# Mixing of two heads in one product of 64 columns

### Which function is being tuned?

```python
# per image: 16 tokens; 16 heads of 16 features
q, k = rope(q), rope(k)
e = jnp.exp(q @ k.T / 4.0)              # per head, 16 x 16
y = (e @ v) / e.sum(-1, keepdims=True)  # the mixing, and its scaling
x = layernorm(x1 + y @ w_out.T) + x     # projection and what follows
```

### What does the change do?

Each pair of heads is mixed by one product of 64 columns, from plain values and the exponentials of both heads: the upper 32 columns hold what the second head's weights make of both heads' values, the lower 32 the first's. Each row of the result is right in one of the two halves. ScalarE now makes two copies of the turned reciprocals, one with the odd head's rows zero and one with the even's; VectorE multiplies all 64 columns by them and then adds the two halves. The values are copied from PSUM in one piece in place of two, and the zeroing of `vz` at the start is gone. What waits for the mixed values to be read out of PSUM now waits for the multiplication (`mix_read`); the projection waits for the addition (`y_ready`). The lists of jobs are the same.

```diff
-        vz = sb("vz", [P, TPH, 2, D])
+        v_sb = sb("v_sb", [P, TPH, D])
+        mixed_sb = sb("mixed_sb", [P, 4, DK, 2, 32])
...
-        rden_t = sb("rden_t", [P, DK, P])
+        rden_t = sb("rden_t", [P, 4, DK, 2, 32])
...
                 if place[job] >= RING:
                     pe.wait_ge(exped, count_before("scores", job))
-                    pe.wait_ge(y_ready, count_before("mix", job))
+                    pe.wait_ge(mix_read, count_before("mix", job))
...
                     for c in range(DK):
-                        for y in range(2):
-                            for i in range(4):
-                                d = c * P + 32 * i
-                                for j in range(4):
-                                    rows = slice(32 * j, 32 * j + 32)
-                                    col = c * 64 + y * 32
-                                    last = nc.tensor.matmul(scores[32 * i:32 * i + 32, j, 256 + c * 32:288 + c * 32],
-                                                            vz[rows, at % TPH, y, d:d + 32],
-                                                            e_sb[rows, i, 0, col:col + 32],
-                                                            start=(y == 0), stop=(y == 1))
+                        for i in range(4):
+                            d = c * P + 32 * i
+                            for j in range(4):
+                                rows = slice(32 * j, 32 * j + 32)
+                                last = nc.tensor.matmul(scores[32 * i:32 * i + 32, j, 256 + c * 64:320 + c * 64],
+                                                        v_sb[rows, at % TPH, d:d + 32],
+                                                        e_sb[rows, i, 0, c * 64:c * 64 + 64], start=True, stop=True)
                     last.then_inc(mixed, 1)
...
-                    for y in range(2):
-                        own = [a.rearrange("p (g y n) -> p g y n", y=2, n=DH)[:, :, y]
-                               for a in (vz[:, at % TPH, y], bank(job)[:, 0:D])]
-                        last = nc.scalar.copy(*own)
-                    last.then_inc(freed(job), 1)
+                    nc.scalar.copy(v_sb[:, at % TPH], bank(job)[:, 0:D]).then_inc(freed(job), 1)
...
                     act_eng.wait_ge(turned_den, at + 1)
-                    nc.scalar.copy(rden_t[:], scores[:, 0:DK, 384:512]).then_inc(rden_t_ready, 1)
+                    turned = scores[:, 0:DK, 384:512].rearrange("p c (j q) -> p c j q", q=32)
+                    for y, own in ((0, even), (1, odd)):
+                        last = nc.scalar.activation(rden_t[:, :, :, y].rearrange("p j c q -> p c j q"), turned, ACT.Copy,
+                                                    scale=own)
+                    last.then_inc(rden_t_ready, 1)
...
-            nc.gpsimd.memset(vz[:], 0.0).then_inc(v_zeroed, 1)
...
-                    nc.vector.tensor_tensor(yt[:, at % 2].rearrange("p c (j q) -> p c j q", q=32),
-                                            scores[:, :, 256:320].rearrange("p j (c q) -> p c j q", q=32),
-                                            rden_t[:].rearrange("p c (j q) -> p c j q", q=32),
-                                            ALU.mult).then_inc(y_ready, 1)
+                    nc.vector.tensor_tensor(mixed_sb[:].rearrange("p j c y q -> p j (c y q)"), scores[:, :, 256:384],
+                                            rden_t[:].rearrange("p j c y q -> p j (c y q)"), ALU.mult)\
+                        .then_inc(mix_read, 1)
+                    dve.wait_ge(mix_read, at + 1)
+                    nc.vector.tensor_tensor(yt[:, at % 2].rearrange("p c (j q) -> p c j q", q=32), mixed_sb[:, :, :, 0],
+                                            mixed_sb[:, :, :, 1], ALU.add).then_inc(y_ready, 1)
```

More of the change, by code:

```diff
@@ L309, in build @@
         rden_t_ready = sem("rden_t_ready")
-        beta_ready, v_zeroed = sem("beta_ready"), sem("v_zeroed")
+        beta_ready, mix_read = sem("beta_ready"), sem("mix_read")
         lsub_ready, ex_ready = sem("lsub_ready"), sem("ex_ready")
@@ L448, in gate_up @@
                     pe.wait_ge(free[RING + src], total[RING + src])
-                    pe.wait_ge(y_ready, NT)
+                    pe.wait_ge(mix_read, NT)
                 for c in range(DK):
@@ L556, in _ @@
                     else:
-                        pe.wait_ge(y_ready, at)
+                        pe.wait_ge(mix_read, at)
                     for i in range(4):
@@ L668, in _ @@
                     arrived(act_eng, job)
-                    if at == 0:
-                        act_eng.wait_ge(v_zeroed, 1)
                     if at >= TPH:
                         act_eng.wait_ge(mixed, at - TPH + 1)
-                    for y in range(2):
-                        own = [a.rearrange("p (g y n) -> p g y n", y=2, n=DH)[:, :, y]
-                               for a in (vz[:, at % TPH, y], bank(job)[:, 0:D])]
-                        last = nc.scalar.copy(*own)
-                    last.then_inc(freed(job), 1)
+                    nc.scalar.copy(v_sb[:, at % TPH], bank(job)[:, 0:D]).then_inc(freed(job), 1)
                 elif kind == "scores":
@@ L862, in _ @@
                     dve.wait_ge(rden_t_ready, at + 1)
-                    nc.vector.tensor_tensor(yt[:, at % 2].rearrange("p c (j q) -> p c j q", q=32),
-                                            scores[:, :, 256:320].rearrange("p j (c q) -> p c j q", q=32),
-                                            rden_t[:].rearrange("p c (j q) -> p c j q", q=32),
-                                            ALU.mult).then_inc(y_ready, 1)
+                    nc.vector.tensor_tensor(mixed_sb[:].rearrange("p j c y q -> p j (c y q)"), scores[:, :, 256:384],
+                                            rden_t[:].rearrange("p j c y q -> p j (c y q)"), ALU.mult)\
+                        .then_inc(mix_read, 1)
+                    dve.wait_ge(mix_read, at + 1)
+                    nc.vector.tensor_tensor(yt[:, at % 2].rearrange("p c (j q) -> p j c q", q=32), mixed_sb[:, :, :, 0],
+                                            mixed_sb[:, :, :, 1], ALU.add).then_inc(y_ready, 1)
                 elif kind == "proj":
```

### Where does the old version spend its time?

How to read it: one execution, slowest core, us unless ns; L and a number is a source line. 1 busy time by engine, 2 the same in 40 slices (tenths; PEclk the granted TensorE clock), 3 DMA queues, 4 the chain that set the end, 5 groups by cost and what they waited for, 6 DMA issues and landing times.

```text
span 394.4 us, 9473 instructions
## 1 busy us (share of the span) xinstructions
PE 369.0 (94%) x3932; PEld 315.5 (80%) x3932; DVE 243.4 (62%) x470; ACT 145.5 (37%) x255; POOL 209.9 (53%) x196
## 2 busy tenths in 40 slices
PE   4998697689988999999999999999999999999996
PEld 3887576567766888888988888888988888888885
DVE  0568457865978586586566554655647557465564
ACT  1115314325556341633343433423424423433221
POOL 2578534956774173544666356546545654662321
PEclk9999969959988999999999999999999999999999
DMA  7830100113210006020122201202310000000011
GB/s 233 312 118 31 57 3 3 30 32 83 84 57 2 3 0 215 16 65 27 43 67 54 55 28 55 70 10 55 79 29 1 2 0 2 0 2 0 1 51 58
DMA packets 10863, 20.04 MB, mean 51 GB/s; under 512 B 1338, under 2 KB 3140, under 8 KB 10820
## 3 DMA queue, kind: packets, MB, share of 16 engines
q1 hardware_dynamic: 10820, 19.43, 15.9%
HBM read 18.38 MB, written 1.05 MB: 49 GB/s over the span
## 4 chain that ended last, share of the span: by engine, by line
PE 84%; DVE 5%; POOL 3%; issue 3%; ACT 2%; DMA 1%; DVEq 0%; SPq 0%; ACTq 0%
PE bank L428 10%; PE bank L429 9%; PE bank L430 9%; PE scores L428 6%; PE scores L429 6%; PE scores L430 6%; PE bank L508 5%; PE bank L461 5%; PE bank L463 5%; PE bank L462 5%; PE scores L462 3%; PE scores L461 3%; PE scores L463 3%; PE scores L568 3%; PE scores L583 2%
## 5 line engine op out<-in xcount | busy, mean ns | idle before, releaser
L787 POOL TENSOR_TENSOR halves<-first,halves 128x512 fp32r<-128x512 f32 x63 | 83.1, 1320 | 122.5 <-ACT halves L716 108.7
L710 ACT ACTIVATE first<-first 128x512 f32<-128x512 f32 x64 | 40.5, 633 | 133.9 <-DVE first L941 133.8
L428 PE MATMUL bank<-xh,whi 128*128 128x512 f32 x160 | 64.4, 403 | 0.1
L941 DVE TENSOR_SCALAR first<-bank,bias 128x512 f32<-128x512 f32 x40 | 30.0, 749 | 55.4 <-PE bank L430 55.4
L429 PE MATMUL bank<-xl,whi 128*128 128x512 f32 x160 | 63.2, 395 | 0.0
L777 POOL TENSOR_TENSOR wlo<-raw,whi 128x512 fp32r<-128x512 f32 x48 | 62.8, 1313 | 0.0
L430 PE MATMUL bank<-xh,wlo 128*128 128x512 f32 x160 | 62.8, 392 | 0.0
L954 DVE SCALAR_TENSOR_TENSOR first<-first 128x512 f32<-128x512 f32 x64 | 48.7, 761 | 2.4 <-POOL halves L787 2.3
L716 ACT CAST halves<-first 128x512 fp32r<-128x512 f32 x64 | 39.6, 619 | 26.0 <-PE bank L463 16.3
L461 PE MATMUL bank<-whi,halves 128*128 128x256 f32 x152 | 43.7, 287 | 0.3 <-POOL halves L787 0.3
L462 PE MATMUL bank<-wlo,halves 128*128 128x256 f32 x152 | 43.4, 286 | 0.0
(11 more groups left out here) (147 smaller groups left out, 728.5 us busy)
## 6 DMA issues: line engine op xcount, KB each, us to landing
raw<-in_wffn SPq DMA_DIRECT2D x40, 256.0 KB, 2.7
raw<-in_x SPq DMA_DIRECT2D x8, 384.0 KB, 5.0
raw<-in_wffn SPq DMA_DIRECT2D x8, 260.0 KB, 2.7
out<-h SPq DMA_DIRECT2D x8, 128.0 KB, 1.8
second<-in_wtok SPq DMA_DIRECT2D x2, 384.0 KB, 4.8
raw<-in_wqkv SPq DMA_DIRECT2D x1, 768.0 KB, 7.8
wo<-in_wo SPq DMA_DIRECT2D x1, 256.0 KB
pos<-in_pos SPq DMA_DIRECT2D x1, 128.0 KB, 6.2
```

The costliest lines, as they stand in the source:

```text
L428: nc.tensor.matmul(dst, wh, xhi, start=first, stop=False)
L710: nc.scalar.activation(swish[:, at % 2], gate[:, at % 2], ACT.Silu, scale=ALPHA)\
L787: nc.gpsimd.tensor_tensor(al[:, at % 4], act[:, at % 2], ah[:, at % 4].bitcast(F32), ALU.subtract).then_inc(al_ready, 1)
L941: nc.vector.tensor_scalar(gate[:, at % 2], gate_ps[buffer_of(at)], bias[e % 2][:, at % IC:at % IC + 1], LIMIT, ALU.add, ALU.min).then_inc( ...
```

### How fast was the old version?

| | |
|---|---|
| median of 3 runs | 392.21 us (391.07 to 396.57) |
| profiled execution | 396.21 us, span 394.4 us |
| granted TensorE clock, mean | 0.968 |
| PE busy | 369.0 us (94%), 3932 instructions |
| DVE busy | 243.4 us (62%), 470 instructions |
| ACT busy | 145.5 us (37%), 255 instructions |
| POOL busy | 209.9 us (53%), 196 instructions |
| chain that ended last | PE 84%, DVE 5%, POOL 3%, issue 3%, ACT 2% |

### What was predicted before the run?

TensorE was taken to work through the attention stage's tiles in order, pausing only for other engines. Shorter mixing and issue pauses against the longer path summed to +0.4 us, nearly cancelling: 392.6 us, range 388.0 to 397.0.

### Faster or slower?

The kernel now needs 2.2% more time.

The changed kernel took 402.84 us (median of 4 runs, 401.44 to 405.77) against 393.25 us of the kernel before (4 runs): a ratio of 1.0217, with a 95% interval of 1.0169 to 1.0265 (the two medians alone give 1.0244). Run again later beside other kernels it was at 1.0193 (1.0105 to 1.0281). It is slower by about 2%, clear of noise; on which side of 2% it lies the intervals leave open. Every ratio compares fast runs alone (a run more than 1.5% above the fastest of its kernel is left out), so it is not always that of the medians printed beside it.

A forecast was written before the change was run, and what follows sets the result against it.

The forecast's parts named there:

- The step that failed: Attention stage, tiles 5 to 7: other products fill the gap, and the 0.5 us saved is largely kept, -1.5 us.
- the forecast for the tiles: Attention stage: +1.8 us in tiles 0, 1, 3, +1.4 in 2, 4, -1.5 in 5 to 7, -1.3 issue pauses; sum +0.4.
- The saving: TensorE's mixing in the attention stage: half the instructions removed, an estimated 0.7 us against 1.22, 0.5 us per tile.
- issue pauses: TensorE's 2.7 us of pauses in front of the mixing may halve too, another 1.3 us saved.
- The length of the path: Behind the transposes: 0.37 us ScalarE's second pass, 0.26 wider multiplication, 0.42 addition; with the handover about 1.1 us longer.
- The addition: VectorE's new step behind the multiplication: adds 256 elements, some 0.42 us more per tile.
- VectorE's multiplication on the chain in tiles 2 and 4: Attention stage, tiles 2 and 4: VectorE is behind and its multiplication lies on the chain, +0.7 us each, +1.4.
- The other side: Strongest way to a slower kernel: no tile keeps its saving, each pays 1.1 us in full, TensorE's longer pauses included; 401 us.

### Why was the prediction wrong?

The forecast was 392.6 us, no change; measured were 402.84 us, slower by about 2%. The main cause: behind the transposes of every tile the path to the projection became longer by 1.0 to 1.7 us, 10.0 us over eight tiles, and TensorE waited for it, 12.3 us for `yt` against 3.9. With the products of 64 columns kept and the path short again (one copy by ScalarE, one multiplication of 256 elements, no addition) TensorE waited 3.9 us for `yt` again, and the kernel was 1.0% faster than before; with the long path, 2.2% slower.

- **The step that failed: that in tiles 5 to 7 other products fill the gap behind the mixing, so that the saving is kept there (-1.5 us).** They had filled the old gap and had nothing left over. In tile 6 of the kernel before `yt` was done 0.15 us ahead of the projection, which began without a wait, and 0.15 us is the handover alone (in tile 1, where TensorE did wait, 58.47 to 58.62); in tiles 5 and 7 it was 0.35 and 0.31 us. A path longer by a microsecond comes out nearly in full there: 1.70, 0.96 and 1.03 us were added, 3.7 in all where none was forecast. With the 1.3 us saved ahead of the transposes these three tiles lost 2.4 us where 1.5 were to be gained. That is 3.9 of the 5.4 us by which the forecast for the tiles missed (+0.4 against 10.0 - 4.3 = +5.8). The slack could be read from the trace of the kernel before, and wasn't.
- **The saving came out right in sum, in part by luck.** The forecast was 0.5 us per tile from half as many mixing instructions, in six tiles, and 1.3 us of issue pauses: 4.3 us. Mixing to transposes became shorter by 4.3 us in the traces, but otherwise spread: the mixing fell from 1.29 to 0.85 us per tile at the full clock, the pauses in front of it from 2.7 to 0.6 us in all, and tile 3, which was to save 0.5, lost 0.55, as TensorE was earlier there and waited 2.7 us for the denominators (1.2 before).
- **The length of the path was nearly right.** The forecast was 0.37 for ScalarE's second pass, 0.26 for the wider multiplication and 0.42 for the addition, 1.1 us with the handover. The two passes took 0.84 us in place of one of 0.37, so 0.47 more; the other two terms came out within 0.01 us where GpSimd was not beside the addition. In tiles 0, 1, 2, 6 and 7 the way from transposes to projection grew by 0.96 to 1.20 us.
- **The addition was mis-sized in three tiles.** It was priced at 0.42 us. In tiles 3, 4 and 5 it took 0.97, 0.85 and 1.31 us, 1.9 us more in sum, each time with a GpSimd instruction running beside it (last section). With the addition left out the kernel was level with the one before (ratio 1.0018), without ScalarE's second pass 1.0% slower.
- **The tiles were told apart wrongly.** The forecast put VectorE's multiplication on the chain in tiles 2 and 4, at 0.7 us each, by the chain's row at 103.74 us; that row is tile 5's. In tile 4 of the kernel before VectorE stood idle for 2.25 us ahead of its multiplication, so it was not behind there. Behind the transposes tiles 2 and 4 took 0.98 and 1.68 us more.
- **The clock was left out.** TensorE's longer pauses were followed by more time at the half clock: by the mean granted clock, 32 us between 44 and 145 us against 24. In tile 4 a wait of 2.72 us was followed by a projection of 2.05 us in place of 1.10, at a granted clock of 0.50 in place of 1.00, and the way to the next mixing grew by 1.6 of the span's 7.5 us. It is the smaller part: with TensorE's waits for `yt` filled in both kernels by products that nobody reads, at a mean clock of 0.95 in both, the change cost 1.5%, so about half a point of the 2% goes with the clock. As filling also alters the waits, and each of these ratios is uncertain by half a per cent or more, that split is an estimate.
- **The other side was named.** The strongest way to a slower kernel was that every tile pays the 1.1 us and none keeps its saving, 401 us. The first half of it is what happened, with 10.0 us paid against 8.8. The saving was not lost, though, and the lower clock was not in that sum; so that 401 lies near the 402.84 is in part luck.

### What carries over to other kernels?

A gap that other work fills has no room to spare until its slack is read: compare the time at which the awaited result is done with the time at which its reader starts, and count a longer path in full where the two lie a handover apart. Halving an engine's instructions is worth what remains after the serial steps that are added behind them on other engines, here 4.3 us saved against 10.0 us added. Waits can also be followed by time at TensorE's lower clock, here a mean of 0.84 with the waits and 0.95 with them filled; to part the two, fill the waits with idle products in both kernels, not only in the slower one.

### What did the runs show of the hardware?

VectorE's addition of two SBUF operands took longer beside GpSimd's work, while the multiplication, with one operand in PSUM, never did (691 to 693 ns in all eight tiles, five of them with a GpSimd instruction beside it). The timeline of the changed kernel in tile 5:

```profile
107.82 0.69 DVE L858 TENSOR_TENSOR mixed_sb<-scores,rden_t 128x512 f32<-128x512 f32 x1 [0.62 <-ACT rden_t L678]
108.31 1.26 POOL L772 TENSOR_TENSOR wlo<-raw,whi 128x512 fp32r<-128x512 f32 x1
108.54 1.31 DVE L862 TENSOR_TENSOR yt<-mixed_sb 128x256 f32<-128x256 f32 x1
...
110.00 1.10 PE L597 MATMUL scores<-wo,yt 128*128 128x256 f32 x4 [0.98 <-DVE yt L862]
```

The multiplication overlaps GpSimd's instruction and keeps its length; the addition starts 0.23 us after that instruction and ends 0.28 us behind it, at 109.85 against 109.57. In tiles 3 and 4 it also ended 0.28 us behind a GpSimd instruction that had begun earlier; in the other five it took 0.42 to 0.43 us. Over all six traces that have this addition, 17 took 0.52 us or more, and every one ended 0.27 to 0.29 us behind a GpSimd instruction. In tile 3 it took 0.97 to 0.99 us in five of them; in the sixth, where GpSimd's instruction ended 0.1 us after the addition began, it took 0.42. No run here gave the addition other operands, so that its second SBUF operand is what matters is read from the overlaps, not tested. The Trainium skill, page "SBUF — State Buffer", section "Who interferes with whom", states the rule: a VectorE instruction with two SBUF inputs contends with a GpSimd instruction that reads SBUF, and one with at most one SBUF input, outside the modes that take both of its port pairs, does not; the trace agrees, 0.42 us otherwise and 0.85 to 1.31 us behind these instructions.

ScalarE's pass with a factor per partition took 474 ns, where the plain copy of the same 256 elements took 371; two passes in a row took 0.84 us. The Trainium skill, page "ScalarE: Activation LUTs", section "What ACT_TABLE_LOAD costs", says that each operand of that kind adds about 93 ns and that passes in a row overlap by about as much; the trace comes near, with 103 ns added and 0.11 us of overlap.

Twenty-four or sixteen products that nobody reads, placed in TensorE's waits, kept it at its upper level (2.4 GHz) for all but some 10 us of 101 (a mean granted clock of 0.95), and made the kernel before faster by 1.1% and the changed one by about 1.6%.
